# Second attention: values multiplied from their PSUM bank, the differences all on VectorE, the values' bias as a matmul

## The chip, the cores and the metric

One Trainium2 chip, eight cores. The kernel runs as one program on all eight; the time is device microseconds of the slowest core, from one launch. The cores don't exchange data.

## The reference, cut to what matters

Four layers, each with a residual, over an input of 4 x 512 x 256: a lightning attention with decays, a feed-forward network (256 to 1024 to 256, weights dequantised from 4 bits plus a low-rank part), a second attention, and the same feed-forward network again. The change touches the second attention:

```python
q, k, v = hidden @ Wq.T + bq, hidden @ Wk.T + bk, hidden @ Wv.T + bv   # 16 heads of q, 8 of k and v, 16 wide
q, k = rope(q), rope(k)
k, v = repeat(k, 2), repeat(v, 2)
qp, kp = softmax_kernel(q, R), softmax_kernel(k, R)   # p = R (x / |x|), features [sin p, cos p] / sqrt(16)
kv  = einsum('bhsf,bhsd->bsfd', kp, v)      # sum over heads, at each position
out = einsum('bhsf,bsfd->bhsd', qp, kv)
return out.reshape(b, s, HID) @ Wo.T + bo
```

There is no sum over positions: at each position, the weight of value head k for query head h is a sum over eight features of cos(p_q - p_k). The kernel writes it as 1 - 2 sin^2 of half the difference, so a weight is -2/8 times (the sum of the squared sines less 4).

## The kernel before, in words

A core has half of the tokens of one of the four batches: two tiles of 128 tokens ("own") and 128 tokens of which it needs the feed-forward result as well ("others", half of whose rows feed the second output tile). All weights stay in SBUF. Matrices are split in a high and a low part of reduced precision, three matmuls for one. There are eight PSUM banks: T (0, 1), M (2, 3), S (4, 5), O (6, 7). The order on each engine is written out by hand, one queue for each, with semaphores between.

The second attention lies between the two feed-forward networks, and overlaps the first network's work for the other tokens (`"1o"`, `"0o"`):

- TensorE: projections of queries and keys with their turned copies, squares of the norms, the random features (L1354; the last, from `q_cos` and `q_sin`, ends with `p_ready`), with `values_b(0)` just ahead of that, the rest of the up projection for the others, `values_b(1)` (signals `v_b_proj`; values of both tiles lie in bank O[0], `V_OUT`), the down projection for the others (L1052 to L1054, waits for VectorE's remainder `hidden_rest`, L342), a few warm-up matmuls (`keep_busy`, L1067), then the products' sums.
- VectorE: phases (L965 to L972), then differences of the phases for all pairs of 8 key and 16 query heads and 8 features: 128 x 1024 a tile, in two halves of 128 x 512 (`differences`, L302). It does three of the four halves and GpSimd the fourth. `hidden_rest` follows.
- ScalarE: sine (L644) and square (L650) of each half, and a copy of the values from PSUM to SBUF (L657, signals `v_moved`).
- GpSimd: its difference, then the values' bias is added in `v_b` (L491).
- VectorE: for each half `mixes` (sum over the features, L982) and `mixes_ready` (L988, adds the constant -4 to 64 numbers a token).
- Products: `products` (L291) multiplies weights of 16 query heads with the values of two value heads, 128 x 512 an instruction. There are four for a tile: VectorE takes value heads 0, 1 and 4, 5, GpSimd 2, 3 and 6, 7. GpSimd then adds its last two heads together (`pair_sum`, L484), so that seven are left.
- TensorE (L1392) transposes and sums the products over the value heads: fp32 matmuls of 128 columns against a permutation, two records each in the profile, 7 x 2 of them for a tile, for tile 0 in S, for tile 1 in M. `otr_ready` tells that a sum is there.
- Then VectorE (L1026) and ScalarE (L670) spread these sums by a mask, TensorE picks the places (L1408), and the output projection follows (L1108). Before L1408 the residuals come into banks T by matmuls with the identity (L1398); they wait for `xb2`: the moved rows plus `bo` (L474), and for the others' tile `x2` (VectorE, L1017) plus `bo` (GpSimd, L500).

The semaphores that matter: `diff_dve`, `diff_pool`, `v_moved`, `v_b`, `mix_ready`, `prod_dve`, `prod_pool`, `prod_pair`, `otr_ready`, `x2_oth`.

Of the kernel before, what the change touches and what calls it, by code (L numbers as in the profile page):

```python
# [19 lines left out]
ALU = mybir.AluOpType  # L20
ACT = mybir.ActivationFunctionType
# [3 lines left out]
P = 128  # L25
# [73 lines left out]
def shape_constants(half):  # L99
# [14 lines left out]
    place = p[:, None] % HD == np.arange(HD)[None, :]  # L114
    c[:, C_PLACE:C_PLACE + HD] = place
    c[:, C_PLACE + 3 * HD:C_PLACE + 4 * HD] = place
    for first, rows in ((0, (R_UP + 2 * RANK, R_DN + RANK)), (1, (R_UP + RANK, R_DN + 2 * RANK))):
# [34 lines left out]
def hybrid_block(nc, x, wqkv, wout, wb, wo, up_q, dn_q, lora, cols, rows, table, table2, out):  # L152
    with ExitStack() as ctx:
# [80 lines left out]
        for n in ("ident_in table_in x_in0 x_in1 x_in2 qkv_in0 qkv_in1 vec_in row_in lora_in up_in dn_in out_in wb_in wo_in table2_in moved_in0 moved_in1 "  # L234
                  "y_out0 y_out1 lora_hi lora_lo bias_r sel_r slopes_neg exps_small exps decay_ready qkv_hi qkv_lo "
                  "out_hi out_lo wb_hi wb_lo wo_hi wo_lo scale_ps ab_ps scaled dequantised up_hi up_lo dn_hi dn_lo v_zero r_block "
                  "ln_chain eps_set variances sd_ready k_proj q_proj qT_ready kT_ready v_proj v_ready k_tr k_dec q_dec mask_act mask_pool u_ready state_chain "
                  "scores_ready probs_ready pv_done o_ready o_hi o_lo attn_out xb0 xb1 xb2 xb3 x1_ready x2_ready x2_oth "
                  "qk_b v_b_proj v_b rope_parts rope_pool q_sq squares_ready p_ready v_bias v_moved norm_chain norm_sq norm_root phase_chain phase_ready diff_dve diff_pool sin_ready sq_sin "
                  "mix_sums mix_ready prod_dve prod_pool prod_pair otr_ready spread_dve spread_act mixed_ready mixed_hi mixed_lo attn_b_out y_ready").split():  # L240
            s[n] = ctx.enter_context(nc.semaphore(n))
# [36 lines left out]
        SPREAD_ACT = 3  # L278
        WARM_START, WARM_PHASES, WARM_LAST = 2, 2, 13

        K_DVE, K_POOL = [(0, 2), (4, 6)], [(2, 4), (6, HKV)]
        K_HALVES = [(0, HKV // 2), (HKV // 2, HKV)]
# [4 lines left out]

        def products(e, t, k0, k1):

            n = k1 - k0  # L290
            return e.tensor_tensor(prod[t].rearrange("p (k h d) -> p k h d", k=HKV, h=H)[:, k0:k1],  # L291
                                   mix_of(t, k0, k1).unsqueeze(3).broadcast_to([P, n, H, HD]),
                                   v_b[:, t, :].rearrange("p (k d) -> p k d", k=HKV)[:, k0:k1].unsqueeze(2).broadcast_to([P, n, H, HD]),
                                   ALU.mult)
# [89 lines left out]
        def _(pool):  # L384
# [78 lines left out]
            pool.wait_ge(s["x1_ready"], 3)  # L463
            bias_to(1, xbias[:, 2:3, :], xn[:, 3:4, :], W_BDN)
            pool.wait_ge(s["wo_hi"], 1)
            pool.tensor_tensor(wo_lo[:], wo_f[:], low(wo_hi[:]), ALU.subtract).then_inc(s["wo_lo"], 1)
# [7 lines left out]
            pool.tensor_tensor(xres[:, 1, :], xres[:, 1, :], row[:, W_BO:W_BO + D], ALU.add).then_inc(s["xb2"], 1)  # L474
            def pool_products(i):
                pool.wait_ge(s["v_b"], 1)
                pool.wait_ge(s["mix_ready"], i + 1)
                products(pool, i // 2, *K_POOL[i % 2]).then_inc(s["prod_pool"], 1)

            def pair_sum(t):  # L480

                pool.wait_ge(s["prod_pool"], 2 * t + 2)
                pair = prod[t][:, (HKV - 2) * D:].rearrange("p (k c) -> p k c", k=2)
                pool.tensor_tensor(pair[:, 0], pair[:, 0], pair[:, 1], ALU.add).then_inc(s["prod_pair"], 1)  # L484

            pool.wait_ge(s["phase_ready"], 2)
            differences(pool, 1, *K_HALVES[1]).then_inc(s["diff_pool"], 1)

            pool.wait_ge(s["v_bias"], 1)
            pool.wait_ge(s["v_moved"], 1)  # L490
            pool.tensor_tensor(v_b[:], v_b[:], v_bias[:].unsqueeze(1).broadcast_to([P, 2, P]), ALU.add).then_inc(s["v_b"], 1)  # L491
            pool_products(0)
            pool_products(1)
            pair_sum(0)
            pool_products(2)
            pool_products(3)
            pair_sum(1)

            pool.wait_ge(s["x2_oth"], 1)
            pool.tensor_tensor(xres[:, 0, :], x2[:, 2, :], row[:, W_BO:W_BO + D], ALU.add).then_inc(s["xb2"], 1)  # L500

        @block.scalar
        def _(act):
# [74 lines left out]
            act.wait_ge(s["row_in"], 16)  # L578
            act.activation(v_bias[:], row[:, W_BVB:W_BVB + P], ACT.Copy, scale=-2.0 / NE).then_inc(s["v_bias"], 1)

# [55 lines left out]
            def sines(i):  # L636

                t, half = i // 2, i % 2
                if i == 3:
                    act.wait_ge(s["diff_pool"], 1)  # L640
                else:
                    act.wait_ge(s["diff_dve"], i + 1)
                d = difference_of(t, *K_HALVES[half])
                act.activation(d, d, ACT.Sin, scale=float(np.pi)).then_inc(s["sin_ready"], 1)  # L644
# [11 lines left out]
            act.wait_ge(s["v_b_proj"], 1)  # L656
            act.activation(v_b[:], V_OUT[:, 0:2 * P].rearrange("p (t c) -> p t c", t=2), ACT.Copy, scale=-2.0 / NE).then_inc(s["v_moved"], 1)  # L657
            squared_sines(0)
# [24 lines left out]
        def _(dve):  # L683
# [305 lines left out]

            def mixed_products(t, half):  # L990
                dve.wait_ge(s["v_b"], 1)
                dve.wait_ge(s["mix_ready"], 2 * t + half + 1)
                products(dve, t, *K_DVE[half]).then_inc(s["prod_dve"], 1)

# [3 lines left out]
            phases(1)  # L998
            differ(0, 1)
            differ(1, 0)  # L1000
            hidden_rest(dve, "0o", 1)
            mixes(0, 0)
# [45 lines left out]
        def _(pe):  # L1048
# [45 lines left out]

            def tok(ps, a_hi, a_lo, cols_, w_hi, w_lo, c0, c1):

                for kt in range(KT):
                    ins = three(ps, (a_hi[:, kt, cols_], a_lo[:, kt, cols_]),
                                (w_hi[:, kt, c0:c1], w_lo[:, kt, c0:c1]), kt == 0, kt == KT - 1)
                return ins  # L1100
# [282 lines left out]
            for t in range(2):  # L1383

                for half in range(2):
                    for sem, n, ks in (("prod_dve", 2 * t + half + 1, range(*K_DVE[half])),
                                       ("prod_pair", t + 1, (HKV - 2,)) if half else ("prod_pool", 2 * t + 1, range(*K_POOL[half]))):
                        pe.wait_ge(s[sem], n)
                        for g in range(KT):
                            for k in ks:  # L1390
                                c0 = k * D + g * P
                                ins = pe.matmul(SUMS[t][g][:, 0:P], prod[t][:, c0:c0 + P], by_place, start=k == 0, stop=k == HKV - 2)  # L1392
                            if k == HKV - 2:
                                ins.then_inc(s["otr_ready"], 1)

            pe.wait_ge(s["xb2"], 2)
            for t in range(2):
# [98 lines left out]
```

## Time and profile before

| | before |
|---|---|
| median of 3 runs | 118.17 us (117.94 to 119.23) |
| profiled execution | 118.01 us |
| its span, slowest core (6) | 115.8 us |
| spans of the cores | 114.5 to 115.8 us |
| TensorE busy | 102.6 us (89%) |
| VectorE busy | 78.5 us (68%) |
| ScalarE busy | 55.5 us (48%) |
| GpSimd busy | 50.8 us (44%) |

The span goes from the first to the last instruction of a core; some 2 us of the execution lie around it. Times of the rows count from the span's start. PE is TensorE, PEld its weight loads, DVE VectorE, ACT ScalarE, POOL GpSimd. A row of a timeline has the start, the time from the first instruction's start to the last one's end, engine and line, and what the operation writes and reads. The names are those of the memory, not of the step: `v_pad` holds the differences (and later a spread), `decay` and `attending` the products of tile 0 and tile 1, `up_f` the rotated queries and then the weights, `after` the values and residuals, `dn_f` the phases. Engines overlap successive instructions, so a start can lie ahead of the end of the one before.

### The profile page before, as it was taken

Reading aid. Unit: us, or ns where it says so; the run is one execution under the profiler, and the core shown is the slowest. Engines: PE = TensorE matmul, PEld = TensorE weight load, DVE = VectorE, ACT = ScalarE, POOL = GpSimd, SP = SyncE. Lnnn points to the kernel's source line nnn. Section 1 sums busy time; section 2 is a strip of 40 time slices with the busy share of each in tenths; the row PEclk is TensorE's granted clock in tenths of the full one; section 3 lists DMA queues with packets and bytes.
Section 4 is the critical chain, followed back from the end, with each engine's and each line's share of the span. In section 5 each row is a group of like instructions: output and inputs, shape, how many; then the busy total and the mean of one; then the engine's idle time right before and its main releaser. Section 6 shows DMA issues by size and latency. Waiting matters only on the chain.

```text
span 115.8 us, 2148 instructions; the slowest of 8 cores (114.5 to 115.8 us)
## 1 busy us (share of the span) xinstructions
PE 102.6 (89%) x834; PEld 85.8 (74%) x834; DVE 78.5 (68%) x182; ACT 55.5 (48%) x121; POOL 50.8 (44%) x46
## 2 busy tenths in 40 slices
PE   0934999999979999899999999996787999999990
PEld 0302986996425766499999999996776969799990
DVE  0299364769999888995476854589999656744211
ACT  5035699999942453555223143259903535223200
POOL 7008910980946996445990302406686700000000
PEclk9996569999999999999999999999999999999999
DMA  4999999970000100000000200000000000000011
GB/s 88 225 257 304 311 277 290 340 263 24 3 0 0 54 36 6 0 0 6 0 0 0 45 0 6 0 0 0 0 6 3 0 0 6 0 0 0 0 45 45
DMA packets 2761, 7.64 MB, mean 66 GB/s; under 512 B 448, under 2 KB 1088, under 8 KB 2496
## 3 DMA queue, kind: packets, MB, share of 16 engines
q1 hardware_dynamic: 2608, 7.45, 21.4%
q8 instruction: 6, 0.10, 0.3%
q10 hardware_dynamic: 144, 0.07, 0.2%
q14 instruction: 3, 0.02, 0.1%
HBM read 7.12 MB, written 0.26 MB: 64 GB/s over the span
## 4 chain that ended last, share of the span: by engine, by line
PE 66%; DVE 24%; DMA 4%; issue 3%; ACT 1%; DVEq 0%
PE bank L1052 9%; PE bank L1054 9%; PE bank L1053 9%; PE bank L1208 4%; DMA xin<-x 4%; DVE attending L275 3%; PE bank L1092 3%; PE bank L1163 3%; PE bank L1392 3%; DVE v_pad L302 3%; PE bank L1067 3%; DVE xn L710 2%; PE bank L1223 2%; PE bank L1087 2%; PE bank L1279 2%
## 5 line engine op out<-in xcount | busy, mean ns | idle before, releaser
L1052 PE MATMUL bank<-dn_hi,h_hi 128*128 128x256 f32 x40 | 11.5, 288 | 1.8 <-DVE h_lows L342 1.8
L1208 PE MATMUL bank<-q_heads,kT 128*128 128x512 f32 x24 | 12.1, 605 | 0.7 <-DVE attending L275 0.7
L342 DVE SCALAR_TENSOR_TENSOR h_lows<-bank,h_hi 128x512 fp32r<-128x512 f32 x10 | 6.8, 688 | 6.7 <-ACT h_hi L611 6.7
L1053 PE MATMUL bank<-dn_hi,h_lows 128*128 128x256 f32 x40 | 11.3, 282 | 0.0
L1054 PE MATMUL bank<-dn_lo,h_hi 128*128 128x256 f32 x40 | 11.3, 281 | 0.0
L611 ACT ACTIVATE h_hi<-bank 128x512 fp32r<-128x512 f32 x10 | 6.0, 599 | 10.9 <-PE bank L1054 9.1
L1052 PE MATMUL bank<-xT_hi,up_hi 128*128 128x256 f32 (+1 forms) x36 | 10.1, 281 | 0.0
L1053 PE MATMUL bank<-xT_hi,up_lo 128*128 128x256 f32 (+1 forms) x36 | 10.0, 279 | 0.0
L1054 PE MATMUL bank<-xT_lo,up_hi 128*128 128x256 f32 (+1 forms) x36 | 10.0, 279 | 0.0
L1052 PEld LDWEIGHTS bank<-dn_hi,h_hi 128*128 128x128 f32 x40 | 7.5, 189 | 2.0 <-DVE h_lows L342 2.0
L408 POOL TENSOR_TENSOR decay<-decay,cst 128x1024 f32<-128x1024 f32 x2 | 4.8, 2392 | 8.6 <-ACT decay L544 8.6
L275 DVE TENSOR_TENSOR attending<-bank,decay 128x512 f32<-128x512 f32 x12 | 8.0, 683 | 0.1
L1061 PE MATMUL bank<-cst,xn 128*128 128x128 f32 x22 | 4.6, 317 | 3.6 <-DVE xn L710 3.5
L443 POOL TENSOR_TENSOR dn_lo<-dn_f,dn_hi 128x512 fp32r<-128x512 f32 x4 | 5.1, 1283 | 5.6 <-ACT dn_hi L570 3.5
L1061 PEld LDWEIGHTS bank<-cst,xn 128*128 128x128 f32 x22 | 2.5, 152 | 6.8 <-issue 3.5
L1054 PEld LDWEIGHTS bank<-dn_lo,h_hi 128*128 128x128 f32 x40 | 7.5, 189 | 0.0
L1053 PEld LDWEIGHTS bank<-dn_hi,h_lows 128*128 128x128 f32 x40 | 7.5, 188 | 0.0
L507 ACT ACTIVATE rs_t<-mv,eps 128x2 f32<-128x2 f32 (+1 forms) x6 | 1.8, 296 | 11.2 <-DVE mv L700 6.3
L390 POOL TENSOR_TENSOR wb_lo<-wb_f,wb_hi 128x256 fp32r<-128x256 f32 x6 | 4.3, 743 | 6.4 <-ACT wb_hi L520 6.4
L1053 PEld LDWEIGHTS bank<-xT_hi,up_lo 128*128 128x128 f32 x36 | 6.8, 190 | 0.1
L1052 PEld LDWEIGHTS bank<-xT_hi,up_hi 128*128 128x128 f32 x36 | 6.8, 190 | 0.1
L1054 PEld LDWEIGHTS bank<-xT_lo,up_hi 128*128 128x128 f32 x36 | 6.8, 190 | 0.0
(204 smaller groups left out, 311.7 us busy)
## 6 DMA issues: line engine op xcount, KB each, us to landing
up_f<-up_q SPq DMA_DIRECT2D x1, 1024.0 KB, 13.1
dn_f<-dn_q SPq DMA_DIRECT2D x1, 1024.0 KB, 17.2
wb_f<-wb SPq DMA_DIRECT2D x1, 896.0 KB, 13.4
wb_f<-wqkv SPq DMA_DIRECT2D x2, 384.0 KB, 6.7
attending<-lora SPq DMA_DIRECT2D x1, 768.0 KB, 10.2
row<-rows SPq DMA_DIRECT2D x1, 576.0 KB, 13.8
xin<-x SPq DMA_DIRECT2D x2, 256.0 KB, 4.3
cst<-table SPq DMA_DIRECT2D x1, 372.5 KB, 8.4
```

Of the source, the lines that this page charges most:

```text
L275: return dve.tensor_tensor(probs[:, i % 4, :].rearrange("p (h q) -> p h q", h=nh), S[i % 2][:, :].rearrange("p (h q) -> p h q", h=nh), dec ...
L302: return e.tensor_tensor(difference_of(t, k0, k1), phase[:, t, 0:128].rearrange("p (h e) -> p h e", e=NE).unsqueeze(1).broadcast_to([P, n, ...
L342: dve.scalar_tensor_tensor(out=dst, in0=ps, scalar=0.0, in1=low(h_hi[:, ms, cols_]), op0=ALU.max, op1=ALU.subtract).then_inc(s[f"h_lo{k}"], 1)
L390: pool.tensor_tensor(qkv_lo[:, kt, c0:c1], qkv_f[:, kt, c0:c1], low(qkv_hi[:, kt, c0:c1]), ALU.subtract).then_inc(s["qkv_lo"], 1)
L408: pool.tensor_tensor(decay[:, sl, :], decay[:, sl, :], cst[:, C_CAUSAL:C_CAUSAL + P].unsqueeze(1).broadcast_to([P, HG, P]), ALU.mult).then ...
L443: pool.tensor_tensor(PARTS_LO[4 + i], PARTS[4 + i], low(PARTS_HI[4 + i]), ALU.subtract).then_inc(s["dn_lo"], 1)
L611: act.activation(h_hi[:, ms, cols_], ps, ACT.Relu).then_inc(s[f"h_hi{k}"], 1)
L1052: pe.matmul(ps, a_hi, b_hi, start=start, stop=False)
L1053: pe.matmul(ps, a_lo, b_hi, start=False, stop=False)
L1054: return pe.matmul(ps, a_hi, b_lo, start=False, stop=stop)
L1061: ins = pe.transpose(features(ps)[:, kt, j * P:(j + 1) * P], xn[:, t, kt * P:(kt + 1) * P], ident)
L1208: pe.matmul(S[i % 2][:, :], slot_keys(kT[:, g, :], sl), q_heads[:, g, h0:h0 + nh, QSLICE[sl]], start=True, stop=True).then_inc(s["scores_r ...
```

## The change

- The values are no longer scaled by -2/8 when they are copied; the factor is in the two permutation tables of the last step (`C_PLACE`) instead.
- The values' bias is no longer added by GpSimd. Each `values_b(t)` begins with one fp32 matmul: a table of blocks of ones (16 x 16) by `v_bias`, now the bias divided by 16, which adds the bias to every row of the bank.
- GpSimd's difference goes to VectorE, which does all four; `hidden_rest` goes ahead of the last two.
- VectorE's products read the values from the PSUM bank, GpSimd's the copy in SBUF. Both wait for `v_moved`.
- Products of tile 1: VectorE takes value heads 0, 1, 4, 5 and also 6, 7; GpSimd only 2, 3. The pair sum of tile 1 is gone, so TensorE has eight heads to sum there instead of seven.
- The bias `bo` of the others' residual is added by GpSimd much earlier, to `xbias` behind `x1_ready`; VectorE's residual (L1017) then writes `xres` itself, and stands between two spreads instead of ahead of them.
- Three warm-up matmuls instead of two.

```diff
-    c[:, C_PLACE:C_PLACE + HD] = place
-    c[:, C_PLACE + 3 * HD:C_PLACE + 4 * HD] = place
+    c[:, C_PLACE:C_PLACE + HD] = -2.0 / NE * place
+    c[:, C_PLACE + 3 * HD:C_PLACE + 4 * HD] = -2.0 / NE * place
...
-        WARM_START, WARM_PHASES, WARM_LAST = 2, 2, 13
-        K_DVE, K_POOL = [(0, 2), (4, 6)], [(2, 4), (6, HKV)]
+        WARM_START, WARM_PHASES, WARM_LAST = 2, 3, 13
+        K_DVE, K_POOL = [[(0, 2), (4, 6)], [(0, 2), (4, 6), (6, HKV)]], [[(2, 4), (6, HKV)], [(2, 4)]]
...
-        def products(e, t, k0, k1):
+        def products(e, t, k0, k1, values):
...
-                                   v_b[:, t, :].rearrange("p (k d) -> p k d", k=HKV)[:, k0:k1].unsqueeze(2).broadcast_to([P, n, H, HD]),
+                                   values.rearrange("p (k d) -> p k d", k=HKV)[:, k0:k1].unsqueeze(2).broadcast_to([P, n, H, HD]),
...
             bias_to(1, xbias[:, 2:3, :], xn[:, 3:4, :], W_BDN)
+            pool.wait_ge(s["xb1"], 2)
+            pool.tensor_tensor(xbias[:, 2, :], xbias[:, 2, :], row[:, W_BO:W_BO + D], ALU.add).then_inc(s["xb1"], 1)
             pool.wait_ge(s["wo_hi"], 1)
...
-            pool.wait_ge(s["phase_ready"], 2)
-            differences(pool, 1, *K_HALVES[1]).then_inc(s["diff_pool"], 1)
-
-            pool.wait_ge(s["v_bias"], 1)
             pool.wait_ge(s["v_moved"], 1)
-            pool.tensor_tensor(v_b[:], v_b[:], v_bias[:].unsqueeze(1).broadcast_to([P, 2, P]), ALU.add).then_inc(s["v_b"], 1)
-            pool_products(0)
-            pool_products(1)
-            pair_sum(0)
-            pool_products(2)
-            pool_products(3)
-            pair_sum(1)
-
-            pool.wait_ge(s["x2_oth"], 1)
-            pool.tensor_tensor(xres[:, 0, :], x2[:, 2, :], row[:, W_BO:W_BO + D], ALU.add).then_inc(s["xb2"], 1)
+            pool_products(0, 0)
+            pool_products(0, 1)
+            pool.wait_ge(s["prod_pool"], 2)
+            pair = prod[0][:, (HKV - 2) * D:].rearrange("p (k c) -> p k c", k=2)
+            pool.tensor_tensor(pair[:, 0], pair[:, 0], pair[:, 1], ALU.add).then_inc(s["prod_pair"], 1)
+            pool_products(1, 0)
...
-            act.activation(v_bias[:], row[:, W_BVB:W_BVB + P], ACT.Copy, scale=-2.0 / NE).then_inc(s["v_bias"], 1)
+            act.activation(v_bias[:], row[:, W_BVB:W_BVB + P], ACT.Copy, scale=1.0 / HD).then_inc(s["v_bias"], 1)
...
-            def mixed_products(t, half):
-                dve.wait_ge(s["v_b"], 1)
-                dve.wait_ge(s["mix_ready"], 2 * t + half + 1)
-                products(dve, t, *K_DVE[half]).then_inc(s["prod_dve"], 1)
+            def mixed_products(t, i):
+                dve.wait_ge(s["v_moved"], 1)
+                dve.wait_ge(s["mix_ready"], 2 * t + min(i, 1) + 1)
+                products(dve, t, *K_DVE[t][i], V_OUT[:, t * P:(t + 1) * P]).then_inc(s["prod_dve"], 1)
...
             differ(0, 1)
+            hidden_rest(dve, "0o", 1)
             differ(1, 0)
-            hidden_rest(dve, "0o", 1)
+            differ(1, 1)
             mixes(0, 0)
...
             mixed_products(1, 1)
-            dve.wait_ge(s["xb1"], 2)
-            dve.wait_ge(s["down_done0o"], 1)
-            dve.tensor_tensor(x2[:, 2, :], T[0][:, 0:D], xbias[:, 2, :], ALU.add).then_inc(s["x2_oth"], 1)
+            mixed_products(1, 2)
...
+                if t == 0:
+                    dve.wait_ge(s["xb1"], 3)
+                    dve.wait_ge(s["down_done0o"], 1)
+                    dve.tensor_tensor(xres[:, 0, :], T[0][:, 0:D], xbias[:, 2, :], ALU.add).then_inc(s["x2_oth"], 1)
...
-                return tok(V_OUT[:, t * P:(t + 1) * P], xT_hi, xT_lo, tile(t), wb_hi, wb_lo, 6 * P, 7 * P)
+                pe.wait_ge(s["v_bias"], 1)
+                pe.matmul(V_OUT[:, t * P:(t + 1) * P], cst[:, C_BLOCK:C_BLOCK + P], v_bias[:], start=True, stop=False)
+                return tok(V_OUT[:, t * P:(t + 1) * P], xT_hi, xT_lo, tile(t), wb_hi, wb_lo, 6 * P, 7 * P, first=False)
...
+                if t == 0:
+                    steps = (("prod_dve", 1, (0, 1)), ("prod_pool", 1, (2, 3)), ("prod_dve", 2, (4, 5)), ("prod_pair", 1, (6,)))
+                else:
+                    steps = (("prod_dve", 3, (0, 1)), ("prod_pool", 3, (2, 3)), ("prod_dve", 4, (4, 5)), ("prod_dve", 5, (6, 7)))
...
-            pe.wait_ge(s["xb2"], 2)
+            pe.wait_ge(s["xb2"], 1)
+            pe.wait_ge(s["x2_oth"], 1)
```

## Rows read from the trace of the kernel before

**Rows 1.** The page: span and slowest core.

```profile
span 115.8 us, 2148 instructions; the slowest of 8 cores (114.5 to 115.8 us)
```

**Rows 2.** Windows: us, busy of PE, PEld, DVE, ACT, POOL, clock, DMA.

```profile
76.70:88.60 11.90, 8.95 (x74) 8.36 (x73) 11.67 (x21) 5.54 (x10) 7.53 (x6) 1.00 0.01 2
```

**Rows 3.** Chain of waits: start, us, what; tile 1's products.

```profile
88.60 3.39 PE bank L1392 x28
```

**Rows 4.** Timeline, VectorE, up to the sums (start, us, idle before).

```profile
76.72 0.62 DVE L965 TENSOR_TENSOR dn_f<-bank,rs_y 128x192 f32<-128x192 f32 x2 [0.35 <-PE bank L1354]
77.98 0.69 DVE L302 TENSOR_TENSOR v_pad<-dn_f 128x512 f32<-128x512 f32 x1
78.86 2.37 DVE L302 TENSOR_TENSOR v_pad<-dn_f 128x512 f32<-128x512 f32 x2
...
81.15 0.68 DVE L342 SCALAR_TENSOR_TENSOR h_lows<-bank,h_hi 128x512 fp32r<-128x512 f32 x1
81.75 0.67 DVE L982 TENSOR_REDUCE up_f<-v_pad 128x64 f32<-128x512 f32 x1
```

**Rows 5.** Timeline, GpSimd, differences, bias, products and pair sums.

```profile
79.02 1.66 POOL L302 TENSOR_TENSOR v_pad<-dn_f 128x512 f32<-128x512 f32 x1 [4.66 <-DVE dn_f L972]
80.64 1.18 POOL L491 TENSOR_TENSOR after<-after,v_bias 128x256 f32<-128x256 f32 x1
82.79 1.57 POOL L291 TENSOR_TENSOR decay<-up_f,after 128x512 f32<-128x512 f32 x1 [0.97 <-DVE up_f L988]
84.56 1.05 POOL L291 TENSOR_TENSOR decay<-up_f,after 128x512 f32<-128x512 f32 x1 [0.19 <-DVE up_f L988]
85.69 1.05 POOL L484 TENSOR_TENSOR decay<-decay 128x256 f32<-128x256 f32 x1
...
88.79 1.57 POOL L291 TENSOR_TENSOR attending<-up_f,after 128x512 f32<-128x512 f32 x1 [0.80 <-DVE up_f L988]
90.44 0.73 POOL L484 TENSOR_TENSOR attending<-attending 128x256 f32<-128x256 f32 x1
```

**Rows 6.** Timeline, VectorE, constants and products.

```profile
82.45 0.20 DVE L988 TENSOR_SCALAR up_f<-up_f 128x64 f32<-128x64 f32 x1
82.75 0.70 DVE L291 TENSOR_TENSOR decay<-up_f,after 128x512 f32<-128x512 f32 x1
...
84.93 1.23 DVE L291 TENSOR_TENSOR decay<-up_f,after 128x512 f32<-128x512 f32 x1
86.08 0.71 DVE L988 TENSOR_SCALAR up_f<-up_f 128x64 f32<-128x64 f32 x1
...
87.31 1.23 DVE L291 TENSOR_TENSOR attending<-up_f,after 128x512 f32<-128x512 f32 x1
```

**Rows 7.** Timeline, VectorE, one input from PSUM beside GpSimd.

```profile
89.36 0.42 DVE L1017 TENSOR_TENSOR after<-bank,xbias 128x256 f32<-128x256 f32 x1
89.70 1.21 DVE L1026 TENSOR_TENSOR decay<-bank,cst 128x1024 f32<-128x1024 f32 x1
```

**Rows 8.** Lines by form, VectorE, 28 to 50 us: us busy, mean ns.

```profile
L275 DVE TENSOR_TENSOR attending<-bank,decay 128x512 f32<-128x512 f32 x12 | 8.0, 683 | 0.1
```

**Rows 9.** Timeline, TensorE, features, down projection, residual.

```profile
75.56 1.05 PE L1354 MATMUL bank<-r_block,up_f 128*128 128x64 f32 x8
...
81.88 0.39 PE L1052 MATMUL bank<-dn_hi,h_hi 128*128 128x256 f32 x1 [1.77 <-DVE h_lows L342]
...
91.91 1.13 PE L1398 MATMUL bank<-after,cst 128*128 128x256 f32 x4
```

**Rows 10.** Timeline, ScalarE, the last square.

```profile
83.11 0.63 ACT L650 ACTIVATE v_pad<-v_pad 128x512 f32<-128x512 f32 x1
```

**Rows 11.** Timeline, GpSimd and VectorE, where the output bias goes.

```profile
62.93 0.42 DVE L714 TENSOR_TENSOR xT_lo<-bank,xT_hi 128x256 fp32r<-128x256 f32 x1 [0.78 <-ACT xT_hi L620]
...
63.49 1.29 POOL L466 TENSOR_TENSOR out_lo<-out_f,out_hi 128x512 fp32r<-128x512 f32 x1 [2.74 <-ACT out_hi L623]
```

**Rows 12.** Windows: a stretch at the lower granted clock.

```profile
12.06:15.47 3.41, 3.41 (x17) 3.41 (x17) 1.41 (x2) 2.82 (x3) 2.88 (x3) 0.50 0.94 323
```

More of the change, by code:

```diff
@@ L238, in hybrid_block @@
                   "scores_ready probs_ready pv_done o_ready o_hi o_lo attn_out xb0 xb1 xb2 xb3 x1_ready x2_ready x2_oth "
-                  "qk_b v_b_proj v_b rope_parts rope_pool q_sq squares_ready p_ready v_bias v_moved norm_chain norm_sq norm_root phase_chain phase_ready diff_dve diff_pool sin_ready sq_sin "
+                  "qk_b v_b_proj rope_parts rope_pool q_sq squares_ready p_ready v_bias v_moved norm_chain norm_sq norm_root phase_chain phase_ready diff_dve sin_ready sq_sin "
                   "mix_sums mix_ready prod_dve prod_pool prod_pair otr_ready spread_dve spread_act mixed_ready mixed_hi mixed_lo attn_b_out y_ready").split():
@@ L474, in _, with pool_products @@
             pool.tensor_tensor(xres[:, 1, :], xres[:, 1, :], row[:, W_BO:W_BO + D], ALU.add).then_inc(s["xb2"], 1)
[L475 to L484, printed above, removed]
-            pool.wait_ge(s["phase_ready"], 2)
-            differences(pool, 1, *K_HALVES[1]).then_inc(s["diff_pool"], 1)
-            pool.wait_ge(s["v_bias"], 1)
-            pool.wait_ge(s["v_moved"], 1)
-            pool.tensor_tensor(v_b[:], v_b[:], v_bias[:].unsqueeze(1).broadcast_to([P, 2, P]), ALU.add).then_inc(s["v_b"], 1)
-            pool_products(0)
-            pool_products(1)
-            pair_sum(0)
-            pool_products(2)
-            pool_products(3)
-            pair_sum(1)
-            pool.wait_ge(s["x2_oth"], 1)
-            pool.tensor_tensor(xres[:, 0, :], x2[:, 2, :], row[:, W_BO:W_BO + D], ALU.add).then_inc(s["xb2"], 1)
+            def pool_products(t, half):
+                pool.wait_ge(s["mix_ready"], 2 * t + half + 1)
+                products(pool, t, *K_POOL[t][half], v_b[:, t, :]).then_inc(s["prod_pool"], 1)
+            pool.wait_ge(s["v_moved"], 1)
+            pool_products(0, 0)
[4 more added lines that the diff above has]
+            pool_products(1, 0)
         @block.scalar
@@ L638, in sines @@
                 t, half = i // 2, i % 2
[L639 to L642, printed above, removed]
+                act.wait_ge(s["diff_dve"], i + 1)
                 d = difference_of(t, *K_HALVES[half])
@@ L656, in _ @@
             act.wait_ge(s["v_b_proj"], 1)
-            act.activation(v_b[:], V_OUT[:, 0:2 * P].rearrange("p (t c) -> p t c", t=2), ACT.Copy, scale=-2.0 / NE).then_inc(s["v_moved"], 1)
+            act.activation(v_b[:], V_OUT[:, 0:2 * P].rearrange("p (t c) -> p t c", t=2), ACT.Copy).then_inc(s["v_moved"], 1)
             squared_sines(0)
@@ L1093, in feat_by_low, with tok @@
                 return ins
-            def tok(ps, a_hi, a_lo, cols_, w_hi, w_lo, c0, c1):
+            def tok(ps, a_hi, a_lo, cols_, w_hi, w_lo, c0, c1, first=True):
                 for kt in range(KT):
                     ins = three(ps, (a_hi[:, kt, cols_], a_lo[:, kt, cols_]),
-                                (w_hi[:, kt, c0:c1], w_lo[:, kt, c0:c1]), kt == 0, kt == KT - 1)
+                                (w_hi[:, kt, c0:c1], w_lo[:, kt, c0:c1]), first and kt == 0, kt == KT - 1)
                 return ins
@@ L1383, in _ @@
             for t in range(2):
[L1385 to L1394, printed above, removed]
-            pe.wait_ge(s["xb2"], 2)
+                if t == 0:
+                    steps = (("prod_dve", 1, (0, 1)), ("prod_pool", 1, (2, 3)), ("prod_dve", 2, (4, 5)), ("prod_pair", 1, (6,)))
+                else:
+                    steps = (("prod_dve", 3, (0, 1)), ("prod_pool", 3, (2, 3)), ("prod_dve", 4, (4, 5)), ("prod_dve", 5, (6, 7)))
+                for step, (sem, n, ks) in enumerate(steps):
+                    pe.wait_ge(s[sem], n)
+                    for g in range(KT):
+                        for k in ks:
+                            c0 = k * D + g * P
+                            ins = pe.matmul(SUMS[t][g][:, 0:P], prod[t][:, c0:c0 + P], by_place, start=k == 0, stop=step == len(steps) - 1 and k == ks[-1])
+                        if step == len(steps) - 1:
+                            ins.then_inc(s["otr_ready"], 1)
+            pe.wait_ge(s["xb2"], 1)
+            pe.wait_ge(s["x2_oth"], 1)
             for t in range(2):
```

## Prediction

> **What bounds the kernel now.** I read the page first, then the windows by stage, the chain of waits, and the timeline of each engine where the chain changes hands. The page gives the span, 115.8 us [rows 1]; the profiled execution took 118.01 us, the median of the runs is 118.17 us. The windows show where TensorE is not busy. From 76.70 to 88.60 us, the second attention's weights and products, TensorE is busy 8.95 us of 11.90 and VectorE 11.67 us: VectorE sets the pace there, at a fully granted clock [rows 2]. The chain of waits says the same and ends that stretch at 88.60, where 28 matmul records over the second tile's products begin without a gap [rows 3]. From there TensorE's own length is the path.
>
> The timeline of VectorE then shows how the stretch is lost: not in work but in stalls. A 512-element difference takes 0.69 us [rows 4], yet the two issued at 78.86 take 2.37 together, and the next instruction starts at 81.15. The regular step is 0.60 us (81.15 to 81.75) [rows 4]. So 81.15 - 78.86 - 1.20 = 1.09 us went into waiting, while GpSimd ran its difference from 79.02 to 80.68 [rows 5]. In the products the same: the one issued at 84.93 takes 1.23 instead of 0.70, and a 64-element addition takes 0.71 instead of 0.20 [rows 6], each until a GpSimd operation ends (85.61, 86.74) [rows 5]. It cuts the other way too: GpSimd's first product, issued with VectorE's, takes 1.57, the next, issued ahead of VectorE's, 1.05 [rows 5].
>
> But operations of VectorE that read one input from PSUM run through GpSimd's: at 89.36 the residual takes 0.42 and at 89.70 the 1024-element spread takes 1.21 us, the length of two 512-element ones, with GpSimd busy until 90.36 [rows 7, 5]. The twelve 512-element multiplications with one PSUM input of the first attention take 683 ns each [rows 8], the same as one from SBUF.
>
> The Trainium skill (SBUF — State Buffer, "Who interferes with whom") has the rule that fits: a VectorE instruction with two SBUF inputs contends with a GpSimd instruction that reads SBUF, one with at most one SBUF input outside the two-port modes does not. The trace agrees, with 1.23 against 0.69 us.
>
> **Head of the stretch.** Each bias matmul is fp32 over 128 columns, two records as in the products. 28 such records fill 88.60 to 91.91, 0.118 us each [rows 3, 9], so one bias matmul is 0.24 us. The first stands ahead of the features of rope, at 75.56, and VectorE waited 0.35 us for exactly those [rows 9, 4]. Nothing covers it: +0.24 us. The second delays the copy of the values, which has room, and the down projection. The v_bias wait is long satisfied.
>
> VectorE now does all four differences and the remainder: phases and one difference as before, then difference, remainder, difference, difference at 0.60 each, with GpSimd silent. Before 2.89 us from 78.86 to the first sum at 81.75, after 4 x 0.60 = 2.40: -0.49. The first sum starts at 81.75 + 0.24 - 0.49 = 81.50, a quarter microsecond earlier. ScalarE's squares end at 83.74 now [rows 10], with 0.24 at 83.98; the last sum that needs them comes at 85.2, so they don't bind.
>
> Dropping GpSimd's bias addition brings nothing of itself: it ended at 81.82 [rows 5], and the first product waited for the weights until 82.65 [rows 6]. Its value is that GpSimd is free.
>
> The third warm-up matmul and the earlier remainder go together: the down projection waited for the remainder until 81.88 [rows 9], now it runs on at about 80.4, done near 81.8, warm-up to 82.5. It is off the path, and it leaves 0.8 us idle.
>
> **The products, step by step** (times as on the old axis).
> - VectorE's first product 82.50 to 83.20, values from PSUM; GpSimd's first 82.54, now unhindered, to 83.60 (1.05).
> - Sum 83.11, constant 83.83 to 84.03 with GpSimd idle, sum 83.95, VectorE's second product 84.55 to 85.25 (before until 86.16 [rows 6]). GpSimd's second 84.18 to 85.23.
> - Constant at 85.17 waits for that: 85.28. The last sum 85.20; VectorE's third product, which opens the second tile, 85.80 to 86.50, against 88.54 now (87.31 + 1.23) [rows 6].
> - GpSimd: pair sum 85.31 to 86.04 (0.73 [rows 5]), its last product to about 87.05. The constant for the last weights, two-port work in SBUF, waits for it: issued 86.40, done 87.10. This is a new stall of some 0.7 us. The last two VectorE products end at 87.9 and 88.5.
>
> TensorE takes 0.118 us a record. It starts at 83.25 and has 16 records until 85.24, with a tenth for the first; the second product is there at 85.30. Then 12 records of the first tile and 32 of the second (four more than now, as the pair sum of the second tile is gone): 44 x 0.118 + 0.1 = 5.29, to 90.59. Now the next matmuls start at 91.91 [rows 9]. All later inputs arrive ahead of need: third product 86.50 for 86.8, GpSimd's 87.05 for 87.7, the last two 87.9 and 88.5 for 88.7 and 89.6. So the new stall costs nothing here; it would from a slip of 0.7 us.
>
> Behind it the residual of the other tokens sits between two spreads on VectorE: first spread 88.4 to 89.6 (1.21), residual 0.42 [rows 7], done near 90.0, before TensorE asks at 90.59; it no longer needs a GpSimd step. The spreads of the second tile then follow TensorE as they do now.
>
> The moved GpSimd addition of the output bias (0.73, a 128x256 addition like the pair sum [rows 5]) falls into GpSimd's 2.74 us of idle time before 63.49; nothing queued there is late. It may hold up one two-input VectorE instruction by as much, ahead of VectorE's own 0.78 us of idle time before 62.93 [rows 11]: 0, and at worst nothing beyond it.
>
> Sum: 90.59 - 91.91 = -1.32; by parts +0.24 (bias), -0.49 (head), -1.79 (third product 88.54 to 86.50, beyond the quarter), +0.47 (four records), +0.25 (records still queued when the third product is ready). Profiled 118.01 - 1.3 = 116.7; on the median 116.85. **I say 116.8.**
>
> Bounds. Bias matmul hidden (0) and TensorE never waiting after its first product: 91.91 - (83.01 + 0.1 + 60 x 0.118) = 1.72, so 116.4. Twice the bias price and 0.15 more in semaphores: 0.9, so 117.2.
>
> A rule that speaks against it: the Trainium skill (Perfetto Trace Analysis, "Optimizing Scalar/DVE Operations") gives VectorE's access overhead as about 60 ns on SBUF and 125 ns on PSUM. By it, an estimate, two products on the path cost 0.13 us more and the time would be about 116.95. The trace has 683 ns from PSUM against 0.69 us from SBUF for the same size, and I go by that.
>
> **Rivals.**
> 1. GpSimd's product stays at 1.57 us even though VectorE reads PSUM (its length would then come from something else it shares). For it: 1.57 appears whenever both multiply from the start. Against it: 1.05 when VectorE sums at the same moment [rows 5]. Then GpSimd's second product ends at 85.9, the constant waits for it, the third product ends at 87.15, GpSimd's last at 88.2, the constant behind that at 88.25, the last product at 89.65, TensorE at 91.1: a gain of 0.8, **117.4**.
> 2. The other side: VectorE's product still waits for GpSimd though its values lie in PSUM, as broadcast weights from SBUF are its other input. The products then go at their present times less the quarter: third one done 88.29, TensorE 32 records from 88.35 with a tenth, 92.2 against 91.91: +0.25, **118.4**, slower than before. It decides from a wait of 0.3 us in the second and third product each: above that the four extra records and the bias eat what the head gave. Against it: the 1.21 us spread through GpSimd's product [rows 7, 5].
> 3. TensorE's clock falls to its lower level in the stage. At granted 0.50 of the full clock, 17 records took 3.41 us [rows 12], 0.20 us each; the sixty product records at that instead of 0.118 (an estimate, no product ran at that level) would cost about 5 us more: **122**. Against it: before the stage TensorE now idles 1.77 us in one piece at granted 1.00 [rows 9, 2]; after, the longest piece is 0.8.
> 4. More goes than I count (no bias cost, quicker hand-overs): **116.2**.
>
> **Numbers.** Forecast 0.66, rival 1 0.16, rival 2 0.09, rival 3 0.02, rival 4 0.07. A measurement of this kernel tells about 1% from no change, so faster means below 117.0. Of the forecast's own range 116.4 to 117.2 some four fifths lie below, with rival 4 that gives 0.59; the rest of it with rival 1 and nearly all of rival 2 is 0.37; slower 0.04. The range takes the forecast, rival 4 and rival 1: 116.2 to 117.7.
>
> **What would show it.** Right: no VectorE difference over 0.7 us; five VectorE products near 0.69 us each whatever GpSimd does; GpSimd's three near 1.05; the features' last records 0.24 later; one 64-element addition near 0.7 us, the last; TensorE's product records without a gap over 0.2 us; the spread matmuls 1.3 us earlier. Wrong: a product of VectorE at 1.2 (rival 2), of GpSimd at 1.57 (rival 1), a gap in TensorE before the last step, a wait for the residual, or a granted clock under 1.

## The result, and the profile after

Over 20 runs of each, the changed kernel has a median of 116.94 us and the kernel before 118.26 us; the ratio is 0.988, with a 95% interval of 0.985 to 0.990. The medians lie 1.3 us apart, the ratio makes it 1.2%, some 1.5 us. The ratio counts fast runs alone: in some executions, whatever the kernel, the chip is in a slower state. The forecast was 116.8.

The profiled execution took 117.59 us, 0.42 less than that of before, though the stage became 1.6 us shorter: its slowest core is core 1, which reached the stage late. The profiles are therefore compared from a fixed point within the core, the squares of the third query tile on TensorE (L1342 before, L1328 after; 128x8). Of what the change touches only GpSimd's moved addition of the output bias stands ahead of them (below). On core 6 of before they start at 74.00, on core 1 of after at 74.80.

VectorE in the changed kernel, core 1, timeline (start, us; it answers to [rows 4, 6, 7]):

```profile
77.75 0.62 DVE L949 TENSOR_TENSOR dn_f<-bank,rs_y 128x192 f32<-128x192 f32 x2 [0.57 <-PE bank L1342]
...
80.49 0.68 DVE L342 SCALAR_TENSOR_TENSOR h_lows<-bank,h_hi 128x512 fp32r<-128x512 f32 x1
81.09 1.28 DVE L302 TENSOR_TENSOR v_pad<-dn_f 128x512 f32<-128x512 f32 x2
82.29 0.68 DVE L966 TENSOR_REDUCE up_f<-v_pad 128x64 f32<-128x512 f32 x1
...
83.30 0.69 DVE L291 TENSOR_TENSOR decay<-up_f,bank 128x512 f32<-128x512 f32 x1
...
85.33 0.68 DVE L291 TENSOR_TENSOR decay<-up_f,bank 128x512 f32<-128x512 f32 x1
85.92 0.18 DVE L972 TENSOR_SCALAR up_f<-up_f 128x64 f32<-128x64 f32 x1
...
86.62 0.67 DVE L291 TENSOR_TENSOR attending<-up_f,bank 128x512 f32<-128x512 f32 x1
87.22 0.60 DVE L972 TENSOR_SCALAR up_f<-up_f 128x64 f32<-128x64 f32 x1
```

Take 0.80 from each start to come to the axis of before. The features wait grew from 0.35 to 0.57 us (the bias matmul); the two differences after the remainder take 1.28 together, no stall; the first sum starts at 81.49. No product takes more than 0.69, and the third starts at 85.82. The one stall left is the last 64-element addition, 0.60. GpSimd in the same stretch (it answers to [rows 5]):

```profile
83.34 1.05 POOL L291 TENSOR_TENSOR decay<-up_f,after 128x512 f32<-128x512 f32 x1 [8.19 <-DVE up_f L972]
84.89 1.06 POOL L291 TENSOR_TENSOR decay<-up_f,after 128x512 f32<-128x512 f32 x1 [0.50 <-DVE up_f L972]
86.03 0.73 POOL L486 TENSOR_TENSOR decay<-decay 128x256 f32<-128x256 f32 x1
86.71 1.05 POOL L291 TENSOR_TENSOR attending<-up_f,after 128x512 f32<-128x512 f32 x1
```

1.05 us even where VectorE multiplies at the same moment. TensorE, timeline (it answers to [rows 9]):

```profile
75.69 0.44 PE L1334 MATMUL bank<-v_bias,cst 128*128 128x128 f32 x2
...
82.76 0.83 PE L1053 MATMUL bank<-cst 128*128 128x128 f32 x6
84.05 3.62 PE L1382 MATMUL bank<-cst,decay 128*128 128x128 f32 x28 [0.45 <-DVE decay L291]
87.50 3.74 PE L1382 MATMUL bank<-cst,attending 128*128 128x128 f32 x32
91.07 1.03 PE L1389 MATMUL bank<-after,cst 128*128 128x256 f32 x4
```

All 60 product records run without a gap, 7.02 us from 84.05 to 91.07; the chain of waits shows them as one piece (it answers to [rows 3]):

```profile
84.05 7.19 PE bank L1382 x60
91.24 0.86 PE bank L1389 x4
```

I call "distance" the time from the squares to the identity matmuls: 91.91 - 74.00 = 17.91 us before, 91.07 - 74.80 = 16.27 after. In either kernel all eight cores agree on it within 0.02 us, so it resolves effects that the whole time does not. The output projection starts 21.22 and 19.66 us after the squares: 1.56 us earlier, of which some 1.3 to 1.5 us arrive in the whole time.

The moved addition does hold up VectorE, as the prediction allowed for [rows 11]: an operation of VectorE that took 0.41 us takes 0.92 beside it. Before (core 6), then after (core 1):

```profile
60.80 0.41 DVE L710 TENSOR_SCALAR xn<-xn,mv,rs_y 128x256 f32<-128x256 f32 x1
```

```profile
61.68 0.74 POOL L466 TENSOR_TENSOR xbias<-xbias,row 128x256 f32<-128x256 f32 x1
61.65 0.92 DVE L694 TENSOR_SCALAR xn<-xn,mv,rs_y 128x256 f32<-128x256 f32 x1
63.73 0.42 DVE L698 TENSOR_TENSOR xT_lo<-bank,xT_hi 128x256 fp32r<-128x256 f32 x1 [0.24 <-ACT xT_hi L607]
```

It is not an operation of two input tensors, as the prediction had it. The idle time that follows shrinks from 0.78 to 0.24 us and takes up the whole of it: `xT_lo` starts at 63.73 - 0.80 = 62.93, exactly as before.

### The profile page after: what moved, and what is told of

Same layout as the page of the kernel before. It is cut to its first block, busy times and chain, and to the rows that moved or that the text cites. A ratio compares the mean times of both kernels' runs of the same rounds, so it can differ in the third digit from the quotient of the medians.

```text
span 115.2 us, 2165 instructions; the slowest of 8 cores (113.4 to 115.2 us)
## 1 busy us (share of the span) xinstructions
PE 102.9 (89%) x844; PEld 86.3 (75%) x844; DVE 77.9 (68%) x184; ACT 55.3 (48%) x121; POOL 44.9 (39%) x42
## 4 chain that ended last, share of the span: by engine, by line
PE 69%; DVE 15%; DMA 8%; issue 2%; ACT 2%; SPq 1%; DVEq 0%
PE bank L1038 9%; PE bank L1040 9%; PE bank L1039 9%; DMA wb_f<-wqkv 8%; PE bank L1382 6%; PE bank L1194 4%; PE bank L1149 3%; DVE attending L275 3%; PE bank L1078 3%; PE bank L1053 3%; DVE v_pad L302 2%; PE bank L1209 2%; PE bank L1073 2%; PE bank L1265 2%; PE bank L1342 2%
## 5 line engine op out<-in xcount | busy, mean ns | idle before, releaser
L698 DVE TENSOR_TENSOR xT_lo<-bank,xT_hi 128x512 fp32r<-128x512 f32 (+1 forms) x6 | 3.8, 644 | 4.4 <-ACT xT_hi L513 3.1
L1194 PEld LDWEIGHTS bank<-q_heads,kT 128*128 128x128 f32 x24 | 3.9, 189 | 3.5 <-issue 3.1
```

The costliest lines, as they stand in the source:

```text
L698: dve.tensor_tensor(xT_lo[:, :, dst], ps, low(xT_hi[:, :, dst]), ALU.subtract).then_inc(s[f"lo{k}"], 1)
L1194: pe.matmul(S[i % 2][:, :], slot_keys(kT[:, g, :], sl), q_heads[:, g, h0:h0 + nh, QSLICE[sl]], start=True, stop=True).then_inc(s["scores_r ...
```

## The experiments

Each was timed in five rounds against the kernel before. The distance is from the profile; where cores agree within 0.02 us one number stands.

| run | distance, us | ratio (95%) |
|---|---|---|
| before | 17.91 | 1 |
| after | 16.27 | 0.988 (0.985 to 0.990) |
| e1 values from SBUF | 17.89 | 1.005 (1.002 to 1.007) |
| e2 PSUM alone | 16.36 | 0.983 (0.981 to 0.986) |
| e3 remainder earlier alone | 17.33, one core 17.47 | 0.993 (0.990 to 0.995) |
| e4 pair sum again | 15.83 | 0.982 (0.979 to 0.986) |
| e5 difference on GpSimd | 16.18 | 0.989 (0.986 to 0.993) |
| e6 no bias matmuls | 16.05 | 0.987 (0.984 to 0.990) |
| e7 values later | 15.79, three cores 18.3 to 18.4 | 1.004 (1.001 to 1.007) |
| e8 e7 and e4 | 15.34, four cores 17.9 | 0.998 (0.995 to 1.001) |
| e10 PSUM and remainder earlier | 15.74 | 0.982 (0.979 to 0.984) |
| e11 e8, half of the values ahead | 15.35 | 0.982 (0.977 to 0.988) |
| e12 e7 with filler | 16.27 | 0.988 (0.987 to 0.990) |
| e13 e10, bias last | 15.51 | 0.976 (0.973 to 0.980) |

**e1, the values from SBUF in the changed kernel.**

```diff
-                products(dve, t, *K_DVE[t][i], V_OUT[:, t * P:(t + 1) * P]).then_inc(s["prod_dve"], 1)
+                products(dve, t, *K_DVE[t][i], v_b[:, t, :]).then_inc(s["prod_dve"], 1)
```

> The changed kernel, but VectorE's five products read the values from the copy in SBUF. I measure the stage by the distance from TensorE's squares of the third query tile (before 74.00, after 74.80) to its identity matmuls for the residual (before 91.91, after 91.07): 17.91 us before, 16.27 after. My theory, that the gain is VectorE's and GpSimd's products no longer waiting for each other: the waits are back, the third VectorE product ends some 1.8 us later than in the changed kernel, and with four more records on TensorE and the bias matmul the distance is 18.1 us, the time 1.00 of before or up to 0.3 us over it. Rival, that the gain lies in GpSimd having less to do and in the differences: distance 16.3 us, ratio 0.988. A slower access to PSUM would make it shorter than 16.27.

VectorE, timeline, core 1:

```profile
82.15 0.69 DVE L291 TENSOR_TENSOR decay<-up_f,after 128x512 f32<-128x512 f32 x1
...
84.32 1.17 DVE L291 TENSOR_TENSOR decay<-up_f,after 128x512 f32<-128x512 f32 x1
85.41 0.71 DVE L972 TENSOR_SCALAR up_f<-up_f 128x64 f32<-128x64 f32 x1
...
86.64 1.17 DVE L291 TENSOR_TENSOR attending<-up_f,after 128x512 f32<-128x512 f32 x1
```

The waits are back and the whole gain is gone: 17.89 us, as before. The two kernels differ in this line alone, so one input's place decides. In e1 too GpSimd adds no values' bias, so it isn't that saving which gained the time.

**e2, that edit alone on the kernel before** (with the bias matmul and the factor in the tables, which it needs; the differences, the order, the split and the residual stay old).

```diff
+                products(dve, t, *K_DVE[half], V_OUT[:, t * P:(t + 1) * P]).then_inc(s["prod_dve"], 1)
...
+                pe.matmul(V_OUT[:, t * P:(t + 1) * P], cst[:, C_BLOCK:C_BLOCK + P], v_bias[:], start=True, stop=False)
```

> The kernel before with only the values read from PSUM by VectorE, and what that needs (the bias by a matmul, the factor in the place tables, no bias addition on GpSimd). GpSimd keeps its difference, the pair sum of the second tile and the residual's bias; the order on VectorE is the old one. My theory: head 0.24 us later than before, products without waits, TensorE then works through 56 records instead of 60. Both cancel the 0.49 us that the head gains in the full change, so the distance is 16.3 us (17.91 before, 16.27 after) and the ratio 0.988, the whole gain of the change. Rival, that the parts add up: without the moved difference and the reordering it keeps some two thirds, distance 16.8 us, ratio 0.992.

16.36 us: 1.55 of the 1.64 us. The rest of the change, taken together, is worth 0.09.

**e3, the remainder earlier, alone on the kernel before.**

```diff
-            differ(1, 0)
             hidden_rest(dve, "0o", 1)
+            differ(1, 0)
```

> The kernel before with one exchange: VectorE does the down projection's remainder ahead of its third difference. My theory: that difference still waits for GpSimd's, but the remainder reads PSUM and fills the wait: the first sum starts 0.60 us earlier, the distance is 17.3 us instead of 17.91, the ratio 0.995, more than the 0.49 us that the difference moved to VectorE together with the exchange brought. Rival, that the stall was GpSimd's work and stays as long whatever stands ahead: distance 17.9, ratio 1.00.

17.33 us, 0.58 less; core 3 has 17.47 (see the last section, on the clock).

**e4, the second tile split as before, in the changed kernel.**

```diff
-            mixed_products(1, 2)
...
+            pool_products(1, 1)
+            pool.wait_ge(s["prod_pool"], 4)
+            pair = prod[1][:, (HKV - 2) * D:].rearrange("p (k c) -> p k c", k=2)
+            pool.tensor_tensor(pair[:, 0], pair[:, 0], pair[:, 1], ALU.add).then_inc(s["prod_pair"], 1)
...
```

> The changed kernel with the second tile's products split as before: VectorE two, GpSimd two and the pair sum, so TensorE sums seven heads instead of eight (28 records instead of 32). My theory: TensorE's own length sets the end of this stage now, and GpSimd's pair sum is done near 0.4 us before it is asked for: distance 16.27 - 0.47 = 15.8 us, ratio 0.984. Rival, that the pair sum on GpSimd comes too late: distance 16.3 or more, and TensorE shows a gap ahead of its last four records.

15.83 us: the new split costs 0.44 us, four records on the engine that now sets the end.

**e5, the fourth difference on GpSimd, in the changed kernel.**

```diff
+            differences(pool, 1, *K_HALVES[1]).then_inc(s["diff_pool"], 1)
...
-            differ(1, 1)
```

> The changed kernel with the fourth difference given back to GpSimd; the remainder still stands ahead of VectorE's third difference. Distance as before from the squares of the third query tile to the identity matmuls: 16.27 us in the changed kernel. My theory, from the run that only exchanged two instructions: VectorE's third difference waits for GpSimd's, but that wait is as long as the fourth difference would have been on VectorE, so the first sum starts 0.1 us earlier: distance 16.2 us, ratio 0.987. That is, moving the difference was worth nothing once the remainder goes first. Rival, that the move earned the 0.49 us of the head: distance 16.8 us, ratio 0.992.

VectorE, timeline, core 0:

```profile
78.73 0.68 DVE L342 SCALAR_TENSOR_TENSOR h_lows<-bank,h_hi 128x512 fp32r<-128x512 f32 x1
79.33 1.19 DVE L302 TENSOR_TENSOR v_pad<-dn_f 128x512 f32<-128x512 f32 x1
80.44 0.67 DVE L971 TENSOR_REDUCE up_f<-v_pad 128x64 f32<-128x512 f32 x1
```

The wait is 0.5 us, less than the 0.60 us step of one more difference of VectorE's own: 16.18 us, 0.09 less than with all four on VectorE. Moving the difference gained nothing; what gained time was the exchange.

**e6, without the bias matmuls, in the changed kernel.**

```diff
-                pe.matmul(V_OUT[:, t * P:(t + 1) * P], cst[:, C_BLOCK:C_BLOCK + P], v_bias[:], start=True, stop=False)
```

> The changed kernel without the two bias matmuls; the values' bias is left out of the computation. My theory: the first of them stands ahead of the features that VectorE waits for and is nowhere covered: distance 16.27 - 0.23 = 16.04 us, ratio 0.986. Rival, that the norms' chain of small VectorE operations sets the start: distance 16.27.

16.05 us, 0.22 less, as priced. The timed ratio can't tell it from the changed kernel's.

**e7, the first tile's values behind the last features, in the changed kernel; one warm-up matmul.**

```diff
-        WARM_START, WARM_PHASES, WARM_LAST = 2, 3, 13
+        WARM_START, WARM_PHASES, WARM_LAST = 2, 1, 13
...
-            values_b(0)
             random_features(2, (q_cos, q_sin), "rope_parts", 6).then_inc(s["p_ready"], 1)
             ffn_up("1o", "0o", OTH, OTH_EARLY)
+            values_b(0)
             values_b(1).then_inc(s["v_b_proj"], 1)
```

> The changed kernel with the first tile's values, with their bias matmul, put behind the last features and the rest of the up projection, and one warm-up matmul instead of three, so that TensorE is free in time. My theory: the features are ready 0.9 us earlier, VectorE then waits for its own norms' chain, which ends at 76.4 on the scale of before against a start at 76.95 with the change: the head is 0.47 us earlier; the copy of the values comes later on ScalarE, but ahead of need. Distance 15.8 us, ratio 0.984. Rival, that the copy of the values holds up ScalarE's squares so that VectorE's sums wait for them: VectorE idle ahead of a sum, distance 16.2.

Five cores did what the theory said, 15.79 us. Three needed 18.3 to 18.4, and the kernel is no faster than before: the median of all its twelve executions is 118.93 us, against 117.90. Core 5, TensorE's timeline, and the windows (us, busy and count of TensorE, its loads, VectorE, ScalarE, GpSimd, granted clock, DMA):

```profile
72.85 0.51 PE L1328 MATMUL bank<-cst,dn_f 128*128 128x8 f32 x4
73.21 0.64 PE L1342 MATMUL bank<-r_block,qT 128*128 128x64 f32 x4
73.68 0.56 PE L1328 MATMUL bank<-cst,dn_f 128*128 128x8 f32 x4
74.10 0.64 PE L1342 MATMUL bank<-r_block,qT 128*128 128x64 f32 x4
74.94 1.10 PE L1342 MATMUL bank<-r_block,up_f 128*128 128x64 f32 x8 [0.20 <-DVE up_f L921]
```

```profile
72.00:76.00 4.00, 3.80 (x35) 3.67 (x33) 2.66 (x10) 1.93 (x3) 1.41 (x2) 1.00 0.00 0
76.00:83.00 7.00, 7.00 (x39) 7.00 (x39) 5.54 (x14) 3.23 (x8) 0.00 (x0) 0.57 0.00 0
83.00:88.00 5.00, 5.00 (x43) 5.00 (x43) 4.78 (x10) 2.52 (x5) 3.86 (x4) 0.92 0.02 5
```

24 narrow records stand together, and within about a microsecond behind their end the granted clock is 0.50, the 1.2 GHz level. It stays there for some 6 us, over the values and the down projection; the values' copy and ScalarE's squares come late and VectorE waits 1.3 us for them.

**e8, e7 and e4 together.**

> Values later and one warm-up matmul, as in the run beside it, together with the second tile's split and pair sum as before the change. If both gains lie one behind the other on the path, they add: distance 16.27 - 0.47 - 0.44 = 15.36 us, ratio 0.980, faster than both kernels. Rival: with the head earlier, GpSimd's pair sum or TensorE's down projection becomes late, and less than 0.6 us is left of the sum of 0.91.

Where the clock held the gains add to 15.34 us; four cores fell and took 17.9. The rival that less would be left was right in the time, but by another cause than the two that it named.

**e10, the edits of e2 and e3 together on the kernel before.**

> The kernel before with two edits: VectorE's products read the values from PSUM (with the bias matmul and the factor in the tables), and the remainder stands ahead of VectorE's third difference. GpSimd keeps its difference, both pair sums and the residual's bias. The first edit alone gave a distance of 16.36 us, the exchange alone took 0.59 us off. My theory: they lie one behind the other on the path and add: 16.36 - 0.59 = 15.77 us, against 16.27 of the full change, ratio 0.983 or below. Rival: with TensorE as the limit, the down projection or GpSimd's last steps (pair sum, then the residual's bias) come too late, and the distance stays above 16.1.

15.74 us: they add, and without the moved difference, the new split and the moved residual the kernel is 0.53 us shorter than the full change.

**e11, e8 with three of the first tile's records ahead of the last features.**

```diff
+            values_b(0, (0,))
             random_features(2, (q_cos, q_sin), "rope_parts", 6).then_inc(s["p_ready"], 1)
             ffn_up("1o", "0o", OTH, OTH_EARLY)
+            values_b(0, (1,))
```

> As the run with values later and the pair sum again, but three of the first tile's records of values (128 columns) stay ahead of the last features; the bias and the other three come later. In the runs with all of them moved, TensorE's granted clock fell to 0.50 on some cores for 6 us, from 2 to 3 us after 24 records of 8 and 64 columns in a row. Distance with the full clock 15.34 us as there, since the features still end ahead of the norms' chain. If what counts is that the narrow records stand together, breaking them up with three wide ones keeps more cores at the full clock: ratio 0.980. If it needs all eight, cores fall as before: granted 0.5 near 76 to 83 us on some cores and a ratio of 0.99 to 1.00.

In the profiled execution all cores kept the clock, 15.35 us. But in four of the six executions one to three cores took 114.3 to 114.9 us where the others took about 112 to 113, and the interval is wide. What those cores did isn't in a trace, so whether they fell in this stage is open.

**e12, e7 with eight wide filler records where the values stood.**

```diff
+            keep_busy(O[0], 4)
             random_features(2, (q_cos, q_sin), "rope_parts", 6).then_inc(s["p_ready"], 1)
```

> As the run with values later (which was slower than before), with four fp32 warm-up matmuls of 128 columns (eight records) where the values stood, ahead of the last features. Nothing else is put back: the values are still late and one warm-up is left. If the fall of the clock comes from the narrow records standing together, no core falls in this stage, the distance is 16.25 us and the ratio 0.988. If it comes from anything later (late values, fewer warm-ups), cores fall as in that run and the ratio stays at 1.00.

Core 0, the same place and the windows:

```profile
74.58 0.64 PE L1342 MATMUL bank<-r_block,qT 128*128 128x64 f32 x4
75.06 1.11 PE L1053 MATMUL bank<-cst 128*128 128x128 f32 x8
76.00 1.00 PE L1342 MATMUL bank<-r_block,up_f 128*128 128x64 f32 x8
```

```profile
76.00:84.00 8.00, 7.88 (x69) 7.69 (x68) 7.15 (x19) 5.71 (x12) 1.06 (x1) 1.00 0.00 0
```

No core fell, the distance is 16.27 to 16.29 us on all, and the ratio is the changed kernel's. The late values and the missing warm-ups are the same as in e7, so they are not the cause. What differs is that eight wide records stand between the narrow ones, and that the last features come later by their length. The filler eats exactly what the move had gained.

**e13, e10 with the bias added last.**

```diff
             random_features(2, (q_cos, q_sin), "rope_parts", 6).then_inc(s["p_ready"], 1)
             ffn_up("1o", "0o", OTH, OTH_EARLY)
+            values_bias(0)
             values_b(1)
+            values_bias(1).then_inc(s["v_b_proj"], 1)
```

> As the run with values from PSUM and the earlier remainder (distance 15.74 us, ratio 0.982), but the bias matmul of each tile is added last, and the first tile's stands behind the last features instead of ahead of them; the six wide records of the first tile's values stay ahead. My theory: the 0.22 us that the bias costs at the head goes, and the narrow records are broken up as in the kernel before, so the clock holds on all cores: distance 15.5 us, ratio 0.980, the fastest of all. Rival: the bias matmul's eight columns blocks were part of what kept the clock, and cores fall in this stage; the ratio is then 0.985 or more, with 0.50 in the granted clock near 76 to 83 us.

15.51 us on all cores, at the full clock in this stage, median 115.19, ratio 0.976: the fastest kernel of the study, better than the change by about 1%. VectorE's wait for the features is back at 0.34:

```profile
76.81 0.62 DVE L962 TENSOR_TENSOR dn_f<-bank,rs_y 128x192 f32<-128x192 f32 x2 [0.34 <-PE bank L1358]
```

## Why the prediction was right, and where it missed

**The mechanism was right and is shown.** The products wait for each other only while both of VectorE's inputs are in SBUF: e1 brings the waits back (1.17 us instead of 0.68), e2 takes them away alone. The places on the path came as worked out: bias matmul +0.24 said, +0.23 in the trace and 0.22 in e6; first sum 81.50 said, 81.49 measured; third product 85.80, measured 85.82; TensorE's start 83.25, measured 83.25; the last constant done 87.10, measured 87.02. One place off the path came otherwise: TensorE idled 0.45 us ahead of the products, not 0.8.

**A term was mis-sized.** The stage ended 1.64 us earlier at the identity matmuls, not 1.32. I had TensorE wait for the second product and added a tenth for each start: 90.59. It never waited, and 60 records took 7.02 us, 0.117 each: 90.27. 0.06 of the miss is the wait, 0.20 the two tenths, 0.06 the record's length. The length of 0.118 came from 88.60 to 91.91, and that stretch had a wait in it: before, the identity matmuls were held until GpSimd's last addition for the residual had ended, at 91.85.

```profile
91.13 0.72 POOL L500 TENSOR_TENSOR after<-after,row 128x256 f32<-128x256 f32 x1
```

In e1, where nothing holds them, 32 records take 3.67 us (87.86 to 91.53), 0.115 each; 28 of these would have ended near 91.8, so the wait was about 0.1 us. Ending it moves the identity matmuls but not the sums that are spread next: the output projection starts only 1.56 us earlier.

**The whole time came nearer to the forecast than the mechanism earns.** The stage gave 0.24 us more than forecast at the output projection, and the median is 0.14 us above the forecast. The nearness is in part luck: something of the gain does not arrive in the whole time (below).

**The head's -0.49 was right as a sum, wrong as a merit of the moved difference.** By e3 the exchange with the remainder gives 0.58 us, by e5 the moved difference takes 0.09 back; together that is the 0.49. The prediction counted both as one edit and did not ask what the exchange does alone.

**The four more records (+0.47)** are 0.44 by e4. The prediction had the price, but not the consequence: they cancel nearly the whole head. So the gain of the change is that of one input's place (e2), and the split should have stayed.

**The rivals.** Rival 1 (GpSimd's product stays at 1.57) and rival 2 (VectorE's product still waits) fell: 1.05 to 1.06 us and at most 0.69. The rule of the Trainium skill on access to PSUM (Perfetto Trace Analysis, "Optimizing Scalar/DVE Operations"), about 125 ns against 60 on SBUF, doesn't show in these lengths: the product takes 0.67 to 0.69 us from PSUM, 0.69 from SBUF in e1.

**Rival 3, the clock, was dismissed with too little.** Its evidence was that TensorE idled 1.77 us at a granted 1.00, and that was core 6 alone. On core 1 of the same execution of the kernel before, the windows read:

```profile
80.00:81.00 1.00, 0.24 (x2) 0.25 (x3) 1.00 (x3) 0.97 (x3) 0.69 (x1) 1.00 0.00 0
81.00:82.00 1.00, 1.00 (x8) 1.00 (x8) 0.86 (x3) 0.97 (x3) 0.33 (x1) 0.75 0.00 0
82.00:83.00 1.00, 1.00 (x7) 1.00 (x6) 0.97 (x3) 0.61 (x1) 1.00 (x1) 0.50 0.00 0
83.00:84.00 1.00, 1.00 (x7) 1.00 (x7) 1.00 (x3) 0.00 (x0) 0.80 (x2) 0.50 0.00 0
84.00:85.00 1.00, 1.00 (x7) 1.00 (x7) 1.00 (x2) 0.00 (x0) 0.92 (x2) 0.54 0.06 16
```

Core 5 fell in the same place (0.66, 0.50, 0.50, 0.63 from 81 to 85 us). Their distance is still 17.92 and 17.91, because VectorE set the pace: a fallen clock cost nothing there. With the change no core fell in this stretch in the profiled execution. The forecast stood, its evidence against this rival did not. Its price of 5 us is untested: in no run does more than the start of the product records fall in a stretch at the lower clock, and the falls of e7, ahead of them, cost 2.6 us.

**What stays open.** Gains in whole time and in distance differ by up to 0.6 us in either direction: by its ratio e2 is 2.0 us faster, its output projection 1.5 us earlier; e1 is 0.6 us slower at an unchanged distance. In the profiled executions the difference lies outside this stage. The cores of after are late from early on: GpSimd's first row of L439 starts at 38.26 us before and at 39.00 after, on the mean of the eight cores, and from there to the squares it is 34.95 and 34.90 us. In e1 the slowest core, 1, needs 21.5 us from the output projection to its end, the other cores 20.5 to 20.7. Whether this belongs to the kernels or to the single executions no run tells.

## What to carry to other kernels

Where VectorE and GpSimd work side by side on operands in SBUF, look for one-microsecond operations whose length is their neighbour's: reading one input from the PSUM bank in which it already lies can free both, and an instruction that reads PSUM is the one to put ahead of a wait. Once that moves the limit to another engine, price every other part of the change anew against that engine; here work given to TensorE to unload GpSimd lost 0.44 us. And read the granted clock of the stage on every core before moving wide matmuls out of a row of narrow ones, or closing the slack that hides a fallen clock.

## What the runs showed of the hardware that I had not expected

With 24 matmul records of 8 and 64 columns together, seven of 16 cores (e7 and e8) were granted 0.50 of the clock within about a microsecond behind the last of them, for some 6 us, though TensorE had paused only for 0.20 us in the three microseconds before; a stage that the same instructions pass in 15.8 us took 18.4. Nine cores kept the full clock with the same records. In the eleven other kernels that keep all of the first tile's values, or the filler, between them (before, after, e1 to e6, e10, e12, e13) that happened in this place on one of 88 cores, core 3 of e3, so with wide records between them the fall was rare, not absent:

```profile
72.00:75.00 3.00, 3.00 (x30) 3.00 (x28) 1.75 (x6) 1.52 (x3) 1.41 (x2) 1.00 0.00 0
75.00:82.00 7.00, 7.00 (x38) 7.00 (x38) 6.23 (x15) 4.33 (x9) 3.18 (x3) 0.55 0.00 0
```

There it cost 0.14 us: the distance is 17.47 us against 17.33 on the other cores.
